# A two-layer gated cross-attention kernel: separate banks for the first batch's second half, attention scores without keys, background transfers and biases moved, a new order table

### Which function is being tuned?

```python
x = x + tanh(g_xattn[0]) * attention(layernorm(x), ctx)       # one head of 128
x = x + tanh(g_ffn[0])   * fp4_ffn(layernorm(x))              # 128 -> 352 -> 128, blockwise quantized
x = x + tanh(g_xattn[1]) * attention16(layernorm(x), ctx)     # 16 heads of 8, then a 128-256-128 MLP
x = x + tanh(g_ffn[1])   * experts(layernorm(x))              # each row to the best of 8 experts, 128-512-128

# the first attention
query, key = x @ Wq + bq, ctx @ Wk + bk
attended = softmax(query @ key.T / sqrt(128)) @ (ctx @ Wv + bv)
# the experts
logits = x @ Wr
out = p_max * (gelu(x @ W1[e] + b1[e]) @ W2[e] + b2[e])       # e = argmax(logits)
```

### What was edited?

1. For batch 0 alone, the second half has banks and buffers of its own in A and B (`apart`), with semaphores for each half. The last batch's second output transpose has its own bank too.
2. The first attention forms no keys: Wq Wk^T is made once (`wqk`), the query side is multiplied by it, and the scores are taken against the context itself.
3. The memsets of `qs`, `ks` and `v_live` go from DVE to POOL, and later in the order.
4. The 13 blank-row transfers and the load of W2 (now in four parts) are issued later, during batches 0 to 3.
5. The transposes ahead of the logits read the row before its layernorm; the mean is folded into a centred router weight, and 1/std into the exponential.
6. In the expert tiles, b2 is added by an instruction of DVE, in place of one matmul for each tile. The splitting of b1 and b2 into bf16 parts is gone. W1 loads beyond the fourth are issued by SP, interleaved with the row loads, and PE turns a tile after the up-projection ahead of it.
7. The order table is new throughout. Loads of all groups, not only the first, wait for the stores of the parts.

The core of the diff:

```diff
+W1_FIRST = 4
+ROWS_FIRST = 4
...
-BLANK_AT = [(0, "s0"), (0, "pT0"), (0, "s1"), (0, "pT1"), (0, "xqT"), (0, "gate0"), (0, "gate1"), (0, "hqT0"),
-            (0, "hqT1"), (0, "cT"), (1, "aT"), (1, "q0"), (1, "s0")]
+BLANK_AT = [(0, "hqT0"), (0, "cT"), (0, "q1"), (1, "s0"), (1, "gate0"), (1, "hqT0"), (1, "cT"), (1, "q1"), (2, "aT"),
+            (2, "s0"), (2, "gate0"), (2, "gate1"), (2, "hqT0")]
+W2_AT = [(2, "cT"), (2, "q1"), (3, "s0"), (3, "gate0")]
...
-        (1, 32, 87, 148, "ctxT"), (3, 38, 92, 158, "k0"), (2, 36, 85, 175, "a_stat"), (4, 41, 93, 184, "a_ln"),
...
+        (0, 29, 87, 145, "ctxT"), (2, 12, 33, 100, "a_stat"), (1, 32, 93, 146, "a_ln"), (7, 37, 104, 155, "aT"),
...
+        wqk = sb("wqk", [P, DT + 1])
...
+        def apart(b, t):
+            return b == 0 and t == 1
+        def a_bank(b, t):
+            return psA[:, 512:1024] if apart(b, t) else psD[:, :]
+        def a_probs(b, t):
+            return (hT[:, :], ou[:, 512:1024]) if apart(b, t) else (p0[:, :], p0T[:, :])
+        def b_bank(b, t):
+            return psB[:, 0:512] if apart(b, t) else psG[:, :]
+        def b_work(b, t):
+            return (hT[:, 0:FI], ou[:, 512:512 + FI]) if apart(b, t) else (th[:, :], u[:, :])
+        def b_turned(b, t):
+            return hT[:, 0:3 * P] if apart(b, t) else hqT[:, :]
+        def o_bank(b, t):
+            return psD[:, :] if b == B - 1 and t == 1 else psX[:, :]
...
+            def load_row(k, row):
+                sp.dma_start(xg[:, k * PAY:(k + 1) * PAY], row_dram[bass.ds(row, P), :]).then_inc(rows_loaded[k], 16)
             sp.wait_ge(plan_dve, PLAN)
-            for k in range(TILES):
-                row = row_of(k)
-                if k == 0:
-                    sp.wait_ge(rows_scattered, 16 * B * NT)
-                sp.dma_start(xg[:, k * PAY:(k + 1) * PAY], row_dram[bass.ds(row, P), :]).then_inc(rows_loaded[k], 16)
+            first = [row_of(k) for k in range(ROWS_FIRST)]
+            sp.wait_ge(rows_scattered, 16 * B * NT)
+            for k, row in enumerate(first):
...
+                load_row(k, row)
+            for k in range(W1_FIRST, TILES):
+                w1_load(sp, k)
+                if k - W1_FIRST + ROWS_FIRST < TILES:
+                    load_row(k - W1_FIRST + ROWS_FIRST, row_of(k - W1_FIRST + ROWS_FIRST))
+        def w1_load(eng, k):
+            if k >= W1_RING:
+                eng.wait_ge(e_up, 2 * (k - W1_RING) + 2)
+            e = eng.value_load(exp_i[0:1, bass.ds(k, 1)], min_val=0, max_val=E - 1)
+            eng.dma_start(slot(w1s, k, F, W1_RING), a["L1_ffn_W1"][bass.ds(e, 1)].rearrange("o d f -> (o d) f")
+                          ).then_inc(w1_slot_loaded[k % W1_RING], 16)
...
-                    if g == 0:
-                        sp.wait_ge(kp_stored, 48 * (b + 1))
+                    sp.wait_ge(kp_stored, 48 * (b + 1))
                     if b:
                         sp.wait_ge(*scoresT.after(b - 1, f"e{g}_7"))
                     load_parts(sp, b, ks, k_parts, g, LK)
-                    if g == 0:
-                        sp.wait_ge(qp_stored, 48 * (b + 1))
+                    sp.wait_ge(qp_stored, 48 * (b + 1))
                     load_parts(sp, b, qs, q_parts, g, LQ)
...
-            @step("k0")
-            def _(b):
-                if b == 0:
-                    pe.wait_ge(wk_loaded, 32)
-                    pe.wait_ge(v_pad, 1)
-                pe.wait_ge(*aact.after(b, "ctxT"))
-                mm4(psD[:, :], wk0[:, :], ctxT[:, :]).then_inc(*ape.step(b, "k0"))
...
-                mm4(psD[:, 0:LQ], wq0[:, :], lnT[:, :]).then_inc(*ape.step(b, "q0"))
+                mm(psD[0:DT + 1, 0:LQ], wqk[:, :], lnT[:, :]).then_inc(*ape.step(b, "q0"))
...
-                    pe.wait_ge(*(aact.after(b, "q0") if t == 0 else adve.after(b, "x10")))
-                    mm4(psD[:, :], q0T[:, t * P:(t + 1) * P], k0T[:, :]).then_inc(*ape.step(b, f"s{t}"))
+                    if b == 0:
+                        pe.wait_ge(v_pad, 1)
+                    pe.wait_ge(*aact.after(b, "q0"))
+                    if t and b:
+                        pe.wait_ge(*adt[0].after(b, "x10"))
+                    mm4(a_bank(b, t), q0T[:, t * P:(t + 1) * P], ctxT[:, :]).then_inc(*apt[t].step(b, f"s{t}"))
...
-                    pe.wait_ge(*(bact.after(b, "xqT") if t == 0 else bdve.after(b, "h0")))
-                    mm4(psG[:, 0:FI], xqT[:, t * P:(t + 1) * P], guT[:, 0:FI]).then_inc(*bpe.step(b, f"gate{t}"))
+                    pe.wait_ge(*bact.after(b, "xqT"))
+                    if t and b:
+                        pe.wait_ge(*bdt[0].after(b, "h0"))
+                    mm4(b_bank(b, t)[:, 0:FI], xqT[:, t * P:(t + 1) * P], guT[:, 0:FI]).then_inc(*bpt[t].step(b, f"gate{t}"))
...
-                pe.wait_ge(*tact.after(b, "d_ln1"))
+                pe.wait_ge(*tdve.after(b, "x3"))
                 for t in range(NT):
-                    last = nc.tensor.transpose(psX[:, t * P:(t + 1) * P], pay[:, t * PAY:t * PAY + D], ident[:, :])
+                    last = nc.tensor.transpose(psX[:, t * P:(t + 1) * P], pay[:, t * PAY + X3:t * PAY + X3 + D],
+                                               ident[:, :])
...
-            mm(down_bank(k), onesb[0:3, :], b_rows[:, bass.ds(e * (F + D) + F, D)], True, False)
             for c in range(FC):
                 pe.wait_ge(e_act, FC * k + c + 1)
-                last = mm(down_bank(k), slot(ehT, k, F, H_RING)[:, c * P:(c + 1) * P], w2e[:, bass.ds(e * F + c * D, D)], False,
-                          c == FC - 1)
+                last = mm(down_bank(k), slot(ehT, k, F, H_RING)[:, c * P:(c + 1) * P], w2e[:, bass.ds(e * F + c * D, D)],
+                          c == 0, c == FC - 1)
...
+            nc.tensor.transpose(psX[:, 0:P], wq0[:, :], ident[:, :]).then_inc(wqk_pe, 1)
+            nc.tensor.transpose(psG[:, 0:DT + 1], wk0[:, :], ident[0:DT + 1, 0:DT + 1]).then_inc(wqk_pe, 1)
+            pe.wait_ge(wqk_act, 2)
+            mm(psX[:, 0:DT + 1], wqT[:, :], wkT[:, :]).then_inc(wqk_pe, 1)
+            mm(psG[0:DT + 1, 0:1], wkT[:, :], bq[:, 0:1]).then_inc(wqk_pe, 1)
...
+            e = dve.value_load(exp_i[0:1, bass.ds(k, 1)], min_val=0, max_val=E - 1)
+            gate = slot(xg, k, PAY)[:, GATE:GATE + 1]
+            nc.vector.scalar_tensor_tensor(slot(eo, k, D), b2_all[:, bass.ds(e * D, D)], gate,
+                                           slot(xg, k, PAY)[:, X3:X3 + D], ALU.mult, ALU.add).then_inc(e_base, 1)
+            dve.wait_ge(e_base, k + 1)
             dve.wait_ge(e_down, k + 1)
-            nc.vector.scalar_tensor_tensor(slot(eo, k, D), down_bank(k), slot(xg, k, PAY)[:, 2 * D:2 * D + 1],
-                                           slot(xg, k, PAY)[:, D:2 * D], ALU.mult, ALU.add).then_inc(e_out, 1)
...
-            dve.memset(pay[:, :], 0.0)
-            dve.memset(ones_rows[:, :], 1.0).then_inc(ones_done, 1)
...
-                    nc.vector.memset(qs[:, :], 0.0).then_inc(stacks_cleared, 1)
-                    nc.vector.memset(ks[:, :], 0.0).then_inc(stacks_cleared, 1)
-                    dve.wait_ge(wq_loaded, 32)
-                    nc.vector.tensor_scalar(bqs[:, 0:1], bq[:, 0:1], float(D) ** -0.5, None,
-                                            ALU.mult).then_inc(bqs_ready, 1)
...
+                    nc.gpsimd.memset(qs[:, :], 0.0).then_inc(stacks_cleared, 1)
...
```

More of the change, by code:

```diff
@@ L322, in flamingo_kernel @@
         bq1_in, bq1_row = room(D)[0:1], room(D)[0:1]
-        b12, b12r = room(F + D)[0:E], room(F + D)[0:E]
-        b12a, b12b, b12c = (room(F + D, BF16)[0:E] for _ in range(3))
+        b12 = room(F)[0:E]
         assert at[0] <= 2 * HG * NC * LQ
@@ L332, in flamingo_kernel @@
         pay = sb("pay", [P, NT * PAY])
+        blank = sb("blank", [P, PAY])
         dT = sb("dT", [P, LQ])
@@ L505, in _ @@
             load(b12[:, 0:F], a["L1_ffn_b1"], b12_loaded)
-            load(b12[:, F:F + D], a["L1_ffn_b2"], b12_loaded)
             load(r3(x_in[:, LQ:B * LQ], (B - 1) * NT), a["x"][1:B].rearrange("b (t p) d -> p (b t) d", p=P),
@@ L560, in n_move, with b2_in @@
                 return f
-            def experts_in(b):
-                if b == 0:
-                    sp.wait_ge(bias_dve, 4)
-                    for s, part in enumerate((b12a, b12b, b12c)):
-                        sp.dma_start(b_rows[s:s + 1, :], part).then_inc(b_rows_loaded, 16)
-            shares = {"ctxT": ctxT, "k1_store": k1_store, "q1_store": q1_store, "up0": experts_in}
+            def b2_in(b):
+                if b == B - 1:
+                    sp.wait_ge(*live.after(b, "live"))
+                    sp.dma_start(b2_all, a["L1_ffn_b2"].rearrange("e d -> (e d)").partition_broadcast(P)
+                                 ).then_inc(b2_loaded, 16)
+            shares = {"ctxT": ctxT, "k1_store": k1_store, "q1_store": q1_store, "x2b": b2_in}
             for g in range(NG):
@@ L613, in _ @@
                 if b:
-                    pe.wait_ge(*adve.after(b - 1, "x11"))
```

(185 more changed lines are left out.)

179 lines of the change are left out of this document (87 added, 92 removed), and 88 rows, old and new, of the table PLACES.

### What did one profiled run look like?

How to read it: one execution, slowest core, us unless ns; L and a number is a source line. 1 busy time by engine, 2 the same in 40 slices (tenths; PEclk the granted TensorE clock), 3 DMA queues, 4 the chain that set the end, 5 groups by cost and what they waited for, 6 DMA issues and landing times.

```text
span 310.2 us, 7214 instructions
## 1 busy us (share of the span) xinstructions
PE 252.2 (81%) x2685; PEld 142.3 (46%) x2689; DVE 194.0 (63%) x509; ACT 159.6 (51%) x371; POOL 97.3 (31%) x224
## 2 busy tenths in 40 slices
PE   3159766658459899898999999999899887799994
PEld 1026422432216434355545555554444443389993
DVE  4694367872446999797989997878682225322221
ACT  2214473364212687385765858776578313054541
POOL 4101232362113544133444345214221221114443
PEclk9996799995857999999999999999999999999998
DMA  4559759822760005030111211611200000697200
GB/s 109 145 137 312 251 164 340 261 72 69 198 87 2 1 4 167 26 79 7 37 55 39 77 41 37 193 40 42 74 3 1 19 19 0 203 344 244 65 11 9
DMA packets 30031, 30.89 MB, mean 100 GB/s; under 512 B 5444, under 2 KB 25115, under 8 KB 29997
## 3 DMA queue, kind: packets, MB, share of 16 engines
q1 hardware_dynamic: 18029, 16.06, 19.1%
q10 hardware_dynamic: 11104, 12.78, 12.7%
q0 software_dynamic: 864, 1.59, 1.5%
HBM read 15.28 MB, written 15.42 MB: 99 GB/s over the span
## 4 chain that ended last, share of the span: by engine, by line
PE 44%; DVE 19%; DMA 11%; POOL 7%; ACT 7%; issue 5%; SPq 5%; POOLq 0%; ACTq 0%; DVEq 0%
PE psC L582 9%; PE psB L582 8%; PE psA L582 7%; DMA qs<-q_parts 7%; DVE nmx L1500 5%; PE psX L587 4%; PE psD L587 4%; PE psG L582 3%; PE psG L587 2%; ACT pT L1165 2%; DMA k_parts<-k1p 2%; SPq L476 2%; POOL rstd L1711 1%; DMA pT<-row_dram 1%; PE psX L837 1%
## 5 line engine op out<-in xcount | busy, mean ns | idle before, releaser
L1500 DVE TENSOR_REDUCE nmx<-psB 128x1 f32<-128x512 f32 x128 | 82.6, 679 | 20.7 <-PE psB L582 19.9
L1165 ACT ACTIVATE pT<-psA 128x512 f32<-128x512 f32 x128 | 70.8, 598 | 13.2 <-PE psA L582 12.1
L582 PE MATMUL psB<-ks,qs 112*128 112x512 bf16 x128 | 46.5, 394 | 13.4 <-DMA qs<-q_parts 11.2
L582 PE MATMUL psA<-qs,ks 115*128 115x256 bf16 x256 | 44.3, 274 | 1.2 <-ACT pT L1165 0.7
L582 PE MATMUL psC<-pT,v_live 128*32 128x256 f32 x512 | 30.9, 382 | 0.3 <-ACT ou L1175 0.3
L582 PEld LDWEIGHTS psA<-qs,ks 115*128 115x128 bf16 x256 | 21.0, 97 | 20.6 <-ACT pT L1165 8.3
L582 PEld LDWEIGHTS psB<-ks,qs 112*128 112x128 bf16 x128 | 11.3, 97 | 34.3 <-issue 13.4
L1916 POOL DMA_INDIRECT out_rows<-pT x15 | 14.7, 983 | 28.5 <-DVE pT L1608 28.2
L582 PEld LDWEIGHTS psC<-pT,v_live 128*32 128x32 f32 x512 | 15.5, 110 | 12.2 <-issue 3.4
L1212 ACT ACTIVATE pT<-psA,b_tiles 128x128 f32<-128x128 f32 x32 | 9.1, 368 | 18.4 <-PE psB L582 11.9
L582 PE MATMUL psG<-k1p,onesb 128*128 128x512 bf16 x68 | 17.3, 380 | 1.5 <-issue 1.5
(11 more groups left out here) (229 smaller groups left out, 473.1 us busy)
## 6 DMA issues: line engine op xcount, KB each, us to landing
row_dram<-ou ACTq DMA_DIRECT2D x13, 650.0 KB, 5.5
w1s<-in_L_ffn_W ACTq DMA_DIRECT2D x15, 256.0 KB, 4.1
ks<-k_parts SPq DMA_DIRECT2D x16, 192.0 KB, 3.2
pT<-row_dram SPq DMA_DIRECT2D x15, 130.0 KB, 4.0
k_parts<-k1p SPq DMA_DIRECT2D x4, 384.0 KB, 2.6
qs<-q_parts SPq DMA_DIRECT2D x16, 96.0 KB, 3.4
k_parts<-k1p SPq DMA_DIRECT2D x4, 256.0 KB, 2.9
ctx_in<-in_ctx SPq DMA_DIRECT2D x4, 192.0 KB, 3.2
```

The costliest lines, as they stand in the source:

```text
L582: return nc.tensor.matmul(o, l, r, start=start, stop=stop, **k)
L1165: nc.scalar.activation(pT[:, o:o + 512], psA[:, (i % 2) * 512:(i % 2) * 512 + 512], ACT.Exp).then_inc(*probs.step(b, f"e{g}_{i}"))
L1500: nc.vector.tensor_reduce(nmx[:, col:col + 1], psB[:, (i % 2) * 512:(i % 2) * 512 + 512], AX_X, ALU.max, negate=True).then_inc(*maxima.ste ...
```

### How long did it take before?

| what | value |
|---|---|
| time, median of 3 runs | 312.51 us (307.49 to 312.89) |
| profiled execution: time / span | 312.0 us / 310.2 us |
| busy: PE, DVE, ACT, POOL | 252.2 (81%), 194.0 (63%), 159.6 (51%), 97.3 us (31%) |
| granted TensorE clock, mean | 0.948 |
| transfers | 30.89 MB, mean 100 GB/s |

### What did the forecast say?

It took a chain of short steps to bound the kernel up to about 88 us, and nearly full PE and DVE from 100 us. Gains of 9 + 2 + 3 + 1.5, about 15.5 us, gave 297 us, between 287 and 305.

### Faster or slower?

The edit cost 1.6% of the run time.

The changed kernel takes 314.60 us (median of 10 runs, 312.60 to 315.66) against 311.13 us for the kernel before (10 runs, 307.28 to 312.89): 1.0155 times as long, 95% interval 1.0107 to 1.0204. All ratios here compare only the fast runs of the two kernels, so they are not the quotients of the medians beside them. The change was forecast at 297 us; it came out slower instead, by 1 to 2%.

What follows compares the result with a forecast made beforehand.

Steps and rivals of the forecast that it cites:

- a matmul less in each expert tile: At the end, in the expert tiles: each tile loses one matmul, counted as 1.5 us gained in all.
- strongest counter-case: Full stretch: new order starves PE and DVE, blank rows cross later batches' loads, ending at 315 us; slower given chance 0.04.
- The start: First batch up to its first scores: 12 us expected from residual, hidden rows and query load, before 3 us taken back.
- the second half's residual: First batch's start: with own banks and the memsets gone, the second residual comes about 7 us earlier.
- its hidden rows in the quantized FFN: First batch, B: hidden rows of the halves were 6.4 us apart; DVE quantizes both, so only some 3 us come back.
- a shorter load of the queries: First batch: the 5.48 us load ran among blank rows and weights; with those moved later, 2 us less.
- the next batch's preparation: It filled the start's gaps and must now run beside C, where PE and DVE are full: 3 us taken back.
- the missing key projections: First attention forms no keys: about 2 us gained.
- The end: After the last attention: 1.5 us each for the transpose before the logits, the first GELU and the expert tiles' matmuls.
- the transpose ahead of the logits: At the end: it waited 1.49 us for the layernorm; counted as 1.5 us gained.
- the first GELU: At the end: it began at 273.52 us, after ACT issued eight weight loads; counted as 1.5 us gained.

### Why was the prediction wrong?

**The main cause.** The changed kernel is slower because its new load of the b2 rows (the bias of the experts' second projection) sits in SP's in-order list just ahead of the last batch's load of the queries and keys of one group of heads, group 2, and waits there until POOL has filled `v_live`, the buffer of that batch's values. PE, DVE and ACT stop: PE waits 11.41 us at 221.24 us, and its next matmuls run at half the clock. With that load alone moved behind all other steps of SP the kernel took 302.92 us instead of 314.60. With only the wait left in its place and the transfer moved it still took 312.45 us. With POOL filling v_live earlier, and all else as in the change, it took 306.68 us. A wait of the same kind put into the kernel before made it 316.97 us against 312.02. The Trainium skill, page "DMA: Bandwidth & Descriptors", section "Anatomy of one DMA — SWDGE (gpsimd) path", says that any semaphore wait happens on the issuing sequencer before dispatch and that the transfer engines just work off their queues. The traces agree for the transfers that SP issues: group 2 was issued at 215.69 us, 0.47 us behind the b2 load and 11 us behind the load of group 3 at 204.67 us; without the b2 load ahead it followed group 3 by 0.51 us (207.51 after 207.00).

**The step that failed.** The prediction counted the b2 change only as a matmul less in each expert tile, and put the load that replaces it at nothing; that load cost 11.7 us. It never asked where the replacement's load stands in SP's order, what it waits for and what stands behind it, though the changed kernel's code shows both the wait and the step it hangs on, and its order table puts that step (628) ahead of the load of group 2 (656), and v_live (569) behind POOL's split of the maxima of group 1 (553) and a scatter (554). Its strongest counter-case was that the new order starves PE and DVE where they are full and blank rows cross the loads of later batches, ending at 315 us. That the time fits is in part luck: what starved them was one wait on SP in the last batch, and the blank rows did their harm at the first batch's store.

**The start, 12 us expected.** The prediction added 7 us for the second half's residual, 3 us for its hidden rows in the quantized FFN and 2 us for a shorter load of the queries. The first scores of the first batch do begin 13.1 us earlier, but by other terms, so the fit is partly luck. The second half's residual came 11.9 us earlier (7 expected), and the two halves' hidden rows 0.6 us apart instead of 6.4, which brings the later of them 14.1 us forward (10 expected). Of that, 11.9 us were left when the store of the queries began, and from there to the first scores it is 12.0 us instead of 13.2, so 1.2 us.

**The transfers, 2 us expected from moving the blank rows.** This was the second failed step. The prediction took the load of the queries in the kernel before (5.48 us) to run among blank rows and weights. It did not: the last blank transfer had been issued at 67.24 us, and what ran beside the load at 82.25 us were the last stores of keys, a load of context rows and the loads of all four groups of heads. The load did get 2.07 us shorter, but not by moving the blank rows: with them at their old places the changed kernel's load was as quick (3.6 us from its issue to the first scores, against 3.5). And the prediction did not look at the store ahead of the load, whose last piece now takes 6.03 us behind five blank transfers issued in the 5.7 us before it. Moving the blank rows also has a good side, since the store begins 3.6 us earlier with them out of the way, but 5.0 us are lost from the store to the load. With the blank rows back at their old places the changed kernel took 309.73 us instead of 314.60: moving them cost 4.9 us (as ratios to the kernel before, 1.0155 with an interval from 1.0107, against 1.0033 with one up to 1.0087, which is 3.8 us).

**The rest.** With the b2 load last on SP and the blank rows at their old places, and everything else of the change kept, the kernel took 298.08 us, 0.968 of the kernel before (0.959 to 0.977). That is close to the forecast 297 us, but the kernel before took 310.36 us in those rounds: the gain is 12.3 us by the medians and 10 us by the ratio, where the forecast without its 2 us for the transfers was 13.5 us. So the other parts held in the main and were a little too high. In the traces, this kernel's first scores come 14.4 us ahead of the kernel before, its last group of heads (the `ou` copy that ends it) 10.8 us ahead and its end 14.9 us ahead. Between the first two the prediction had 3 us lost, since the next batch's preparation now runs where PE and DVE are full, and 2 us won by the missing key projections, together 1 us lost; 3.7 us were. That each of these terms held is not shown.

**The end, 4.5 us expected.** From the `ou` copy that ends the last group of heads to the end of the span it is 63.4 us before and 60.1 us after, so 3.3 us. The prediction gave 1.5 us each to the transpose ahead of the logits, to the first GELU and to the expert tiles. The transpose gave almost nothing: the logits come 3.94 us after the residual they are made from instead of 4.59, since the copy of its result stands behind the layernorm in ACT's list. The first GELU comes 24.5 us after the start of that `ou` copy instead of 27.1, which is 2.6 of the 3 us for these two. A steady expert tile takes 1.90 us instead of 2.25, as the start-to-start time of its chain rows shows (281.99 to 283.89 against 276.29 to 278.54). Over 15 tiles that would be about 5 us, but from the first GELU to the end it is only 0.7 us less (36.0 against 36.7): the third tile's GELU starts 5.9 us after the first's instead of 2.4. PE waited 0.56 us for the second tile's rows there, and the granted clock was 0.75 from 275 to 280 us, against 1.00 before.

### What carries over to other kernels?

A load that is new in an in-order issuing list is priced by what it waits for and by what stands behind it, not by its bytes: follow its semaphore through the list of the engine that gives it, and put a load that is needed late at the end of the list. When background transfers are moved away from one hand-over through DRAM, look at the store and the load of every hand-over that they now meet, and change one at a time, since here the good parts of the change were hidden by two bad ones.

### What did the runs show of the hardware?

A standstill costs more than its length, because the clock falls with it. In the changed kernel PE worked until about 209.8 us at 1.00, did nothing, and resumed at 221.24 us at 0.50, which is 1.2 GHz; the stretch from 225 to 230 us still shows 0.87. With a wait added to the kernel before, PE was idle for 6.84 us only, and its clock is 0.50 from 220 to 225 us too, where it resumed. The Trainium skill, page "TensorE: Matmul & The Clock Gate", section "What's actually happening", gives 1.2 GHz as the clock of an idle engine, and these traces agree.

A store to DRAM of 384 KB in three pieces, from the first issue until the load behind it could be issued, took 2.75 us when one blank transfer (650 KB) had been issued in the 5.7 us before it, and 7.75 us when five had been, although the blank rows were issued by ACT and the store by SP. The transfer engines were full in the second case, at 336 GB/s from 58 to 68 us.
